# Attention scores from full fp32 operands, in place of three matmuls on split operands

## The chip, the cores and the metric

The kernel runs on one core of one Trainium2 chip. The metric is device time in microseconds (us) of one execution. Five engines work side by side and meet only at semaphores: TensorE (PE in the profile, with PEld for its weight loads), VectorE (DVE), ScalarE (ACT), GpSimd (POOL) and the DMA queue of SyncE (SP).

## The reference

A transformer layer on 16 sequences of 64 tokens, width 512, with 256 context rows for each sequence: cross attention, then a cumulative attention, then a feed-forward part. Only the cross attention is touched:

```
q = qdq(layernorm(x)) @ qdq(wq).T + bq          # int8-rounded operands
k, v = split(ctx @ wkv.T + bkv)
attn = softmax(einsum('bnhd,bmhd->bhnm', q, k) / sqrt(Dh))   # 16 heads of 32
o = einsum('bhnm,bmhd->bnhd', attn, v)
x = x + qdq(o) @ qdq(wp).T + bp
```

The whole layer is computed in float32 precision, and the scores feed an exponential.

## The kernel before

The attention runs in 64 steps `u = 4*b + g`, for sequence `b` (0 to 15) and group `g` of four heads. Eight steps (two sequences, 128 tokens) make one token tile `t`. Every engine has its program written out by hand in the order of these steps, and waits on semaphores for the others.

TensorE does in step `u`, in this order: the scores of `u` (`ps_s`, line 590), the transposes of the probabilities of `u-1` (`ps_pt`, line 632), probabilities times values for `u-2` (`ps_o`, line 647), and then a quarter of the key and value projection of the next sequence (`ps_kv`, lines 149 to 151: 12 matmuls of 256 columns for a key group, 6 of 512 columns for half a value block). Some steps have more at their end: `spread` (line 529, a matmul of `ones` with four diagonal matrices `diag`, in steps 0 and 5), `turn_x` (536, 537), `project_q` (545), the turning of the output weight (522) and of the output codes (375), and the output projection (387).

Matmuls are precise here by splitting: an operand of float32 is kept as a high part rounded to the type fp32r and a low part, the remainder, also fp32r, and a product is the sum of three fp32r matmuls, low*high + high*low + high*high (`split3`, lines 149 to 151). The scores do the same by hand. For a group of four heads the contraction is 128 rows long (4 heads of 32); it is cut in two tiles of 64 rows (`i` = 0 and 1, two heads each), and `qd` holds the queries on a block diagonal, so that one tile gives the scores of two heads for 64 tokens: 128 output rows, 256 key columns, its own PSUM bank. So a step has three times two matmuls of 64 rows.

The parts come about as follows. ScalarE evicts the key projection with its bias to `k_h` (`key_hi`, line 704), then VectorE reads the same PSUM bank again and writes the remainder `k_l` (`key_lo`, line 869). For the queries ScalarE makes `q_f`, spreads it to `qd_h` in four instructions of 32 rows (`queries_high`, line 726), and VectorE (sequences 0 and 1, line 942) or GpSimd (the others, line 473) writes the remainder `qd_l`, four instructions again. The scores wait for `s_klo` and `s_qd`.

VectorE does in step `u`: the maximum of the scores (`nmax`, line 994), `key_lo` for the next sequence, then whatever is due in that step: the query of the next tile, statistics, the int8 codes of the output weight (lines 973 to 983, steps 4 to 13), of the attention output, and the divisions by the sums of the exponentials. ScalarE does in step `u`: the copy of the turned probabilities `pT` (804), the two exponentials (`probs`, 797, behind `nmax`), `key_hi`, every other step `value` (709), and what is due. In step 11 that is, behind `value`, the rounding of the last rows of the output weight (`near_output_weight`, lines 814 and 816), for which VectorE waits in the same step. TensorE's scores of `u` wait for the exponentials of `u-1`, since both use the banks `ps_s`.

Of the kernel before, what the change touches and what calls it, by code (L numbers as in the profile page):

```python
# [16 lines left out]
ALU = mybir.AluOpType  # L17
# [24 lines left out]
def block_program(nc, a, out):  # L42
# [212 lines left out]
    c_raw = sb(pa, "c_raw", [P, 2, KC, M])  # L255
    k_h = sb(pa, "k_h", [P, 2, G, M], F32R)
    k_l = sb(pa, "k_l", [P, 2, G, M], F32R)
    v_sb = sb(pa, "v_sb", [P, 2, 2, D])
    q_t = sb(pa, "q_t", [P, G, P])
    q_f = sb(pa, "q_f", [P, G, P])  # L260
    qd_h = sb(pa, "qd_h", [P, 2, G, 2, P], F32R)
    qd_l = sb(pa, "qd_l", [P, 2, G, 2, P], F32R)
    nmax = sb(pa, "nmax", [P, 2, 2])
# [42 lines left out]
    s_kt = sem("s_kt")  # L306
    s_khi = sem("s_khi")
    s_klo = sem("s_klo")
    s_vps = sem("s_vps")
# [4 lines left out]
    s_qf = sem("s_qf")  # L314
    s_qh = sem("s_qh")
    s_qd = sem("s_qd")
# [109 lines left out]
    def attention_gpsimd(pool):  # L426
# [40 lines left out]

        def queries_low(b):
            pool.wait_ge(s_qh, 4 * (b + 1))
            for j in range(4):  # L470
                r = slice(32 * j, 32 * j + 32)
                c = slice(N * (j % 2), N * (j % 2) + N)
                pool.tensor_tensor(qd_l[r, b % 2, :, j // 2, c], q_f[r, :, b % 2 * N:(b % 2 + 1) * N],  # L473
                                   f32(qd_h[r, b % 2, :, j // 2, c]), ALU.subtract).then_inc(s_qd, 1)
            pool.wait_ge(s_qd, 4 * (b + 1))

        def split_ctx(b):
# [3 lines left out]

        pool.memset(f32(qd_h[:]), 0.0).then_inc(s_qz, 1)
        pool.memset(f32(qd_l[:]), 0.0).then_inc(s_qz, 1)
        pool.wait_ge(s_qz, 2)
        pool.wait_ge(s_const, 16)
# [11 lines left out]
        for b in range(B):  # L497
            t = b // 2
            if b + 2 < B:
                split_ctx(b + 2)  # L500
            if 1 <= b < B - 1:
                queries_low(b + 1)
            if b % 2 == 0:

                if t + 2 < T:
                    normalise(t + 2)
                if t == 0:
                    pool.wait_ge(s_small, 96)
                if t >= 2:
                    pool.wait_ge(s_x1, t - 1)  # L510
                pool.tensor_tensor(xb[:, t % 2], x_sb[:, t], bp_bc[:], ALU.add).then_inc(s_xb, 1)
                pool.wait_ge(s_xb, t + 1)
            elif t + 2 < T:
                quantise(t + 2)

    def attention_tensor(pe):
# [33 lines left out]
        def project_k(b, g):  # L550

            pe.wait_ge(s_csplit, b + 1)
            if b == 0 and g >= 2:
                pe.wait_ge(s_klo, g - 1)
            elif b >= 1:
                pe.wait_ge(s_klo, G * b + g)
            for c in range(KC):
                w = slice(g * P, (g + 1) * P)
                ins = split3(key_bank(b, g), kw_h[:, c, w], kw_l[:, c, w], c_h[:, b % 2, c], c_l[:, b % 2, c],
                             c == 0, c == KC - 1)  # L560
            ins.then_inc(s_kt, 1)
# [13 lines left out]
        def scores(u):  # L575
            b, g = u // G, u % G
            pe.wait_ge(s_klo, u + 1)
            pe.wait_ge(s_qd, 4 * (b + 1))
            if u == LAST + 1:
                pe.wait_ge(s_klo, U)  # L580
                pe.wait_ge(s_vsb, 2 * B)
# [4 lines left out]
            banks = score_banks(u)  # L586
            for n, (q, k) in enumerate(((qd_l, k_h), (qd_h, k_l), (qd_h, k_h))):
                for i in range(2):
                    r = slice(64 * i, 64 * i + 64)
                    ins = pe.matmul(banks[:, i], q[r, b % 2, g, i], k[r, b % 2, g], start=(n == 0), stop=(n == 2))  # L590
            ins.then_inc(s_s, 1)
# [25 lines left out]
        for u in range(U + 2):  # L617
# [5 lines left out]
            if 1 <= u <= U:  # L623

                pe.wait_ge(s_exp, 2 * u)
                if u >= 2:
                    pe.wait_ge(s_ptc, u - 1)
                else:
                    pe.wait_ge(s_klo, G)
                for c in range(2):  # L630
# [61 lines left out]
    def attention_scalar(act):  # L692
# [8 lines left out]

        def key_hi(b, g):
            act.wait_ge(s_kt, G * b + g + 1)
            nc.scalar.activation(k_h[:, b % 2, g], key_bank(b, g), ACT.Identity,  # L704
                                 bias=bk[:, g:g + 1]).then_inc(s_khi, 1)

# [11 lines left out]

        def queries_high(b):
            act.wait_ge(s_qf, G * (b // 2 + 1))  # L720
            if b >= 2:
                act.wait_ge(s_s, G * (b - 1))
            for j in range(4):
                r = slice(32 * j, 32 * j + 32)
                c = slice(N * (j % 2), N * (j % 2) + N)
                nc.scalar.activation(qd_h[r, b % 2, :, j // 2, c], q_f[r, :, b % 2 * N:(b % 2 + 1) * N],  # L726
                                     ACT.Copy).then_inc(s_qh, 1)

# [43 lines left out]
        copy_q(0)  # L772
        key_hi(0, 0)
        copy_x(0)
        key_hi(0, 1)
        value(0, 0)
        near_weight(3)
        copy_q(1)
        key_hi(0, 2)
# [38 lines left out]
        for u in range(U):  # L818
# [47 lines left out]
    def attention_vector(v):  # L866
        def key_lo(b, g):
            v.wait_ge(s_khi, G * b + g + 1)
            v.scalar_tensor_tensor(k_l[:, b % 2, g], key_bank(b, g), bk[:, g:g + 1], f32(k_h[:, b % 2, g]),  # L869
                                   ALU.add, ALU.subtract).then_inc(s_klo, 1)  # L870

        def query(t):
# [57 lines left out]
        def x_scale(t):  # L930
# [4 lines left out]
            v.engine_nop().then_inc(s_xs, 1)  # L935

        def queries_low(b):
            v.wait_ge(s_qh, 4 * (b + 1))
            for j in range(4):
                r = slice(32 * j, 32 * j + 32)  # L940
                c = slice(N * (j % 2), N * (j % 2) + N)
                v.tensor_tensor(qd_l[r, b, :, j // 2, c], q_f[r, :, b * N:(b + 1) * N],
                                f32(qd_h[r, b, :, j // 2, c]), ALU.subtract).then_inc(s_qd, 1)

# [1098 lines left out]
```

## Time and profile before

| what | us |
|---|---|
| median of 3 runs | 822.33 (821.64 to 822.33) |
| profiled execution, its own time | 822.77 |
| its span in the profile | 821.0 |
| TensorE busy | 716.3 (87%) |
| VectorE busy | 528.2 (64%) |
| ScalarE busy | 370.0 (45%) |
| GpSimd busy | 364.2 (44%) |

A busy share is an average over stages that differ. The first scores start at 53.94 us of the span, those of step 17 at 164.83 us, and the attention hands over to the next part at about 400 us; the remaining 421 us hold the cumulative attention and the feed-forward part. The span is 1.8 us shorter than the execution's own time.

### The profile page before, as it was taken

What the parts mean: (1) busy time and instruction counts of PE and PEld (TensorE: products, weight loads), DVE (VectorE), ACT (ScalarE), POOL (GpSimd) and SP (SyncE); (2) the same over time, 40 slices, a digit from 0 to 9 for tenths busy, and PEclk for the clock granted to TensorE, in tenths of its full rate; (3) what the DMA queues carried; (4) which work ended last, traced back from release to release, by engine and by line L of the source; (5) the groups of instructions that cost most, each with busy time, mean ns of one, the idle gap of its engine ahead of it and who ended that gap; (6) DMA issues with size and microseconds to landing.
All of it is one profiled execution on the core that took longest, in us unless ns stands there. A gap on an engine that the chain in (4) does not pass through costs nothing.

```text
span 821.0 us, 12635 instructions
## 1 busy us (share of the span) xinstructions
PE 716.3 (87%) x4746; PEld 574.0 (70%) x4746; DVE 528.2 (64%) x975; ACT 370.0 (45%) x812; POOL 364.2 (44%) x285
## 2 busy tenths in 40 slices
PE   0558887999999999999789998999999999999860
PEld 0447676787878777787577776788888788888630
DVE  6966677656565555545858777354434589666687
ACT  3543755656565656564635656312122233212231
POOL 6442478776767676422100004543534335355003
PEclk9978999999999999999579999999999999999955
DMA  9020000040000000000030002423232222310002
GB/s 346 7 103 26 1 28 27 26 181 27 27 26 28 26 27 28 1 2 1 28 128 0 1 1 74 146 81 115 78 115 77 92 79 99 116 39 1 1 1 103
DMA packets 11230, 47.49 MB, mean 58 GB/s; under 512 B 1889, under 2 KB 2209, under 8 KB 10657
## 3 DMA queue, kind: packets, MB, share of 16 engines
q1 hardware_dynamic: 11168, 46.68, 16.2%
q8 instruction: 38, 0.62, 0.3%
q14 instruction: 24, 0.19, 0.1%
HBM read 44.58 MB, written 2.10 MB: 57 GB/s over the span
## 4 chain that ended last, share of the span: by engine, by line
PE 63%; DVE 25%; ACT 7%; issue 4%; POOL 1%; DMA 1%; DVEq 0%; ACTq 0%
PE ps_qkv L149 9%; PE ps_qkv L150 9%; PE ps_qkv L151 9%; PE ps_kv L149 5%; PE ps_kv L150 4%; PE ps_kv L151 4%; PE ps_pt L632 3%; PE ps_s L590 3%; PE ps_o L647 3%; ACT probs L797 3%; DVE nmax L994 2%; ACT k_h L704 1%; DVE k_l L869 1%; DVE stat L176 1%; DVE o_n L1085 1%
## 5 line engine op out<-in xcount | busy, mean ns | idle before, releaser
L1204 POOL TENSOR_TENSOR parts<-raw,parts 128x1536 fp32r<-128x1536 f32 (+1 forms) x38 | 116.7, 3077 | 164.8 <-ACT parts L1198 164.8
L149 PE MATMUL ps_kv<-parts 128*128 128x256 f32 (+1 forms) x376 | 130.8, 348 | 0.0
L150 PE MATMUL ps_kv<-parts 128*128 128x256 f32 (+1 forms) x376 | 123.7, 329 | 0.0
L151 PE MATMUL ps_kv<-parts 128*128 128x256 f32 (+1 forms) x376 | 122.5, 326 | 0.0
L149 PE MATMUL ps_qkv<-yT_h,parts 128*128 128x512 f32 x256 | 101.7, 397 | 3.7 <-POOL parts L1204 3.4
L151 PE MATMUL ps_qkv<-yT_h,parts 128*128 128x512 f32 x256 | 101.3, 396 | 0.0
L150 PE MATMUL ps_qkv<-yT_l,parts 128*128 128x512 f32 x256 | 101.3, 396 | 0.0
L869 DVE SCALAR_TENSOR_TENSOR k_l<-ps_kv,bk,k_h 128x256 fp32r<-128x256 f32 x62 | 30.0, 484 | 107.5 <-ACT k_h L704 107.3
L1671 ACT ACTIVATE xf<-ps_qkv 128x512 f32<-128x512 f32 x32 | 19.0, 595 | 148.8 <-PE ps_qkv L151 148.8
L1725 DVE TENSOR_TENSOR z<-ps_qkv,xf 128x512 f32<-128x512 f32 x32 | 22.1, 691 | 97.8 <-PE ps_qkv L151 95.6
L797 ACT ACTIVATE probs<-ps_s,nmax 128x256 f32<-128x256 f32 x124 | 57.5, 470 | 46.5 <-DVE nmax L994 45.8
L149 PEld LDWEIGHTS ps_kv<-parts 128*128 128x128 f32 x376 | 74.4, 198 | 5.7 <-issue 0.2
L151 PEld LDWEIGHTS ps_kv<-parts 128*128 128x128 f32 x376 | 74.3, 198 | 5.7
L150 PEld LDWEIGHTS ps_kv<-parts 128*128 128x128 f32 x376 | 74.8, 199 | 2.7
L473 POOL TENSOR_TENSOR qd_l<-q_f,qd_h 32x256 fp32r<-32x256 f32 x56 | 42.1, 751 | 61.4 <-ACT qd_h L726 58.1
L804 ACT ACTIVATE pT<-ps_pt 128x512 f32<-128x512 f32 x64 | 38.0, 594 | 66.0 <-PE ps_pt L632 65.7
L149 PEld LDWEIGHTS ps_qkv<-yT_h,parts 128*128 128x128 f32 x256 | 48.1, 188 | 16.0 <-POOL parts L1204 4.6
L151 PEld LDWEIGHTS ps_qkv<-yT_h,parts 128*128 128x128 f32 x256 | 48.1, 188 | 11.6
L150 PEld LDWEIGHTS ps_qkv<-yT_l,parts 128*128 128x128 f32 x256 | 48.1, 188 | 11.5
L1729 DVE CAST hid_h<-z 128x512 fp32r<-128x512 f32 x32 | 52.7, 1647 | 3.2 <-PE ps_y L151 2.1
L479 POOL TENSOR_TENSOR parts<-c_raw,parts 128x1024 fp32r<-128x1024 f32 x16 | 38.4, 2398 | 33.5 <-ACT parts L700 32.9
L994 DVE TENSOR_REDUCE nmax<-ps_s 128x2 f32<-128x512 f32 x62 | 42.8, 691 | 15.9 <-PE ps_s L590 13.8
(392 smaller groups left out, 1651.5 us busy)
## 6 DMA issues: line engine op xcount, KB each, us to landing
raw<-in_wffn SPq DMA_DIRECT2D x32, 768.0 KB, 4.2
c_raw<-in_ctxT SPq DMA_DIRECT2D x16, 512.0 KB, 3.4
raw<-in_wqkvT SPq DMA_DIRECT2D x1, 3072.0 KB, 12.0
raw<-in_wkvT SPq DMA_DIRECT2D x4, 512.0 KB, 8.4
out<-raw SPq DMA_DIRECT2D x8, 256.0 KB, 2.2
x_sb<-in_x SPq DMA_DIRECT2D x1, 1536.0 KB, 12.5
raw<-in_wq SPq DMA_DIRECT2D x1, 1024.0 KB, 6.5
raw<-in_wp SPq DMA_DIRECT2D x1, 1024.0 KB, 4.6
```

The source lines that it names most:

```text
L149: nc.tensor.matmul(out_ap, ll, rh, start=start, stop=False)
L150: nc.tensor.matmul(out_ap, lh, rl, start=False, stop=False)
L151: return nc.tensor.matmul(out_ap, lh, rh, start=False, stop=stop)
L473: pool.tensor_tensor(qd_l[r, b % 2, :, j // 2, c], q_f[r, :, b % 2 * N:(b % 2 + 1) * N], f32(qd_h[r, b % 2, :, j // 2, c]), ALU.subtract). ...
L479: pool.tensor_tensor(c_l[:, b % 2], c_raw[:, b % 2], f32(c_h[:, b % 2]), ALU.subtract).then_inc(s_csplit, 1)
L590: ins = pe.matmul(banks[:, i], q[r, b % 2, g, i], k[r, b % 2, g], start=(n == 0), stop=(n == 2))
L797: nc.scalar.activation(probs[:, v % 3, i], score_banks(v)[:, i], ACT.Exp, bias=nmax[:, v % 2, i:i + 1], accum_out=sums[:, v // 8 % 2, v // ...
L804: nc.scalar.activation(pT[:, (u - 1) % 2].rearrange("p c n -> p (c n)"), ps_pt[:].rearrange("p c i n -> p (c i n)"), ACT.Copy).then_inc(s_ ...
L869: v.scalar_tensor_tensor(k_l[:, b % 2, g], key_bank(b, g), bk[:, g:g + 1], f32(k_h[:, b % 2, g]), ALU.add, ALU.subtract).then_inc(s_klo, 1)
L994: v.tensor_reduce(nmax[:, u % 2], score_banks(u), X, ALU.max, negate=True).then_inc(s_max, 1)
L1204: ins = nc.gpsimd.tensor_tensor(f_l[:, n % NR, w], f_raw[:, n % NR, w], f32(f_h[:, n % NR, w]), ALU.subtract)
L1729: v.tensor_copy(hid_high(n), hid).then_inc(s_hidh, 1)
```

## The change

The keys and queries are kept as one float32 tensor each (`k_sb`, `qd`) and a score tile is one matmul of float32 operands. `key_hi` becomes `key` and `queries_high` becomes `spread_queries`, with the same instructions to a float32 output; `key_lo` and both `queries_low` go, and so does one of two memsets at the start. What waited for the low parts waits for `s_k` and for `s_qd` from ScalarE.

```diff
-    k_h = sb(pa, "k_h", [P, 2, G, M], F32R)
-    k_l = sb(pa, "k_l", [P, 2, G, M], F32R)
+    k_sb = sb(pa, "k_sb", [P, 2, G, M])
-    qd_h = sb(pa, "qd_h", [P, 2, G, 2, P], F32R)
-    qd_l = sb(pa, "qd_l", [P, 2, G, 2, P], F32R)
+    qd = sb(pa, "qd", [P, 2, G, 2, P])
...
-        def queries_low(b):
-            pool.wait_ge(s_qh, 4 * (b + 1))
-            for j in range(4):
...
-                pool.tensor_tensor(qd_l[r, b % 2, :, j // 2, c], q_f[r, :, b % 2 * N:(b % 2 + 1) * N],
-                                   f32(qd_h[r, b % 2, :, j // 2, c]), ALU.subtract).then_inc(s_qd, 1)
-            pool.wait_ge(s_qd, 4 * (b + 1))
...
-        pool.memset(f32(qd_h[:]), 0.0).then_inc(s_qz, 1)
-        pool.memset(f32(qd_l[:]), 0.0).then_inc(s_qz, 1)
-        pool.wait_ge(s_qz, 2)
+        pool.memset(qd[:], 0.0).then_inc(s_qz, 1)
+        pool.wait_ge(s_qz, 1)
...
-            if 1 <= b < B - 1:
-                queries_low(b + 1)
...
             elif b >= 1:
-                pe.wait_ge(s_klo, G * b + g)
+                pe.wait_ge(s_k, G * b + g)
...
         def scores(u):
             b, g = u // G, u % G
-            pe.wait_ge(s_klo, u + 1)
+            pe.wait_ge(s_k, u + 1)
             pe.wait_ge(s_qd, 4 * (b + 1))
...
-            for n, (q, k) in enumerate(((qd_l, k_h), (qd_h, k_l), (qd_h, k_h))):
-                for i in range(2):
-                    r = slice(64 * i, 64 * i + 64)
-                    ins = pe.matmul(banks[:, i], q[r, b % 2, g, i], k[r, b % 2, g], start=(n == 0), stop=(n == 2))
+            for i in range(2):
+                r = slice(64 * i, 64 * i + 64)
+                ins = pe.matmul(banks[:, i], qd[r, b % 2, g, i], k_sb[r, b % 2, g], start=True, stop=True)
...
-        def key_hi(b, g):
+        def key(b, g):
             act.wait_ge(s_kt, G * b + g + 1)
-            nc.scalar.activation(k_h[:, b % 2, g], key_bank(b, g), ACT.Identity,
-                                 bias=bk[:, g:g + 1]).then_inc(s_khi, 1)
+            nc.scalar.activation(k_sb[:, b % 2, g], key_bank(b, g), ACT.Identity, bias=bk[:, g:g + 1]).then_inc(s_k, 1)
...
-                nc.scalar.activation(qd_h[r, b % 2, :, j // 2, c], q_f[r, :, b % 2 * N:(b % 2 + 1) * N],
-                                     ACT.Copy).then_inc(s_qh, 1)
+                nc.scalar.activation(qd[r, b % 2, :, j // 2, c], q_f[r, :, b % 2 * N:(b % 2 + 1) * N],
+                                     ACT.Copy).then_inc(s_qd, 1)
...
-        def key_lo(b, g):
-            v.wait_ge(s_khi, G * b + g + 1)
-            v.scalar_tensor_tensor(k_l[:, b % 2, g], key_bank(b, g), bk[:, g:g + 1], f32(k_h[:, b % 2, g]),
-                                   ALU.add, ALU.subtract).then_inc(s_klo, 1)
...
-        key_lo(0, 0)
         query_weight_codes(1)
-        key_lo(0, 1)
...
-        queries_low(0)
         for u in range(END):
...
-            if b + 1 < B:
-                key_lo(b + 1, g)
...
             if u == 0:
-                queries_low(1)
                 v.wait_ge(s_dsgn, 1)
```

On VectorE, this is what stands before the change from the first scores' maximum (step 0) to the maximum of step 2; `diag` feeds TensorE's `spread`, `w_max` and `smat` are work on weights that is due in step 1:

```order
L942 TENSOR_TENSOR qd_l<-q_f,qd_h 32x4x64 x4
L994 TENSOR_REDUCE nmax<-ps_s 128x2
L869 SCALAR_TENSOR_TENSOR k_l<-ps_kv,bk,k_h 128x256
L942 TENSOR_TENSOR qd_l<-q_f,qd_h 32x4x64 x4
L987 TENSOR_SCALAR diag<-ident,dsgn 128x128 x4
L176 BN_STATS stat<-x_sb 128x6
L177 BN_AGGR mv<-stat 128x2
L994 TENSOR_REDUCE nmax<-ps_s 128x2
L869 SCALAR_TENSOR_TENSOR k_l<-ps_kv,bk,k_h 128x256
L928 TENSOR_REDUCE w_max<-raw 128x4
L1070 TENSOR_SCALAR smat<-sw_bc,dsgn 128x128 x4
L994 TENSOR_REDUCE nmax<-ps_s 128x2
```

And this is what stands there with the change (line numbers are those of the changed kernel):

```order
L963 TENSOR_REDUCE nmax<-ps_s 128x2
L956 TENSOR_SCALAR diag<-ident,dsgn 128x128 x4
L176 BN_STATS stat<-x_sb 128x6
L177 BN_AGGR mv<-stat 128x2
L963 TENSOR_REDUCE nmax<-ps_s 128x2
L905 TENSOR_REDUCE w_max<-raw 128x4
L1031 TENSOR_SCALAR smat<-sw_bc,dsgn 128x128 x4
L963 TENSOR_REDUCE nmax<-ps_s 128x2
```

The work of a step now stands directly behind the maximum, with no instruction between that needs the key projection of the same step.

On TensorE, before the change, the end of step 0 and the head of step 1:

```order
L529 MATMUL ps_m<-diag,ones 128x128 x4
L590 MATMUL ps_s<-k_h,qd_l 128x256 x2
L590 MATMUL ps_s<-k_l,qd_h 128x256 x2
L590 MATMUL ps_s<-k_h,qd_h 128x256 x2
L632 MATMUL ps_pt<-ident,probs 128x128 x4
```

And with the change:

```order
L513 MATMUL ps_m<-diag,ones 128x128 x4
L573 MATMUL ps_s<-k_sb,qd 128x256 x2
L615 MATMUL ps_pt<-ident,probs 128x128 x4
```

Six matmuls of the type fp32r became two of float32; all else on TensorE stands where it stood.

## Rows read from the trace of the kernel before

**Rows 1.** Stretches: length, each engine's busy time (instructions), granted TensorE clock, DMA
```profile
54.00:163.86 109.86, 93.85 (x792) 77.67 (x792) 72.87 (x152) 59.44 (x154) 67.74 (x68) 0.91 0.06 20
205.25:246.64 41.39, 40.72 (x382) 32.88 (x382) 24.35 (x52) 25.39 (x69) 29.40 (x32) 1.00 0.08 27
111.80:115.00 3.20, 3.20 (x14) 3.10 (x15) 2.81 (x11) 0.43 (x1) 0.29 (x1) 0.50 0.00 0
142.50:145.70 3.20, 3.20 (x27) 2.80 (x26) 2.93 (x5) 2.45 (x6) 1.18 (x1) 0.50 0.00 0
```

**Rows 2.** Waits, 54 to 164 us: who for whom, us in total, times, longest
```profile
DVE k_l L869 <- ACT k_h L704: 28.6, 17, 3.1
...
PE ps_s L590 <- ACT probs L797: 11.4, 8, 3.1
...
PE ps_s L590 <- DVE qd_l L942: 6.2, 1, 6.2
...
PE ps_m L529 <- DVE diag L987: 4.4, 1, 4.4
```

**Rows 3.** Timeline of VectorE, step 5: start, us, instruction, [idle before, releaser]
```profile
93.87 0.69 DVE L994 TENSOR_REDUCE nmax<-ps_s 128x2 f32<-128x512 f32 x1
96.01 0.48 DVE L869 SCALAR_TENSOR_TENSOR k_l<-ps_kv,bk,k_h 128x256 fp32r<-128x256 f32 x1 [1.45 <-ACT k_h L704]
...
100.44 0.69 DVE L994 TENSOR_REDUCE nmax<-ps_s 128x2 f32<-128x512 f32 x1
```

**Rows 4.** Groups by line, VectorE, whole span: busy us, mean ns | idle before
```profile
L869 DVE SCALAR_TENSOR_TENSOR k_l<-ps_kv,bk,k_h 128x256 fp32r<-128x256 f32 x62 | 30.0, 484 | 107.5 <-ACT k_h L704 107.3
```

**Rows 5.** Timeline, 49 to 67 us: before the first scores, and step 0
```profile
50.20 3.48 ACT L726 ACTIVATE qd_h<-q_f 32x256 fp32r<-32x256 f32 x8
52.03 1.76 DVE L942 TENSOR_TENSOR qd_l<-q_f,qd_h 32x256 fp32r<-32x256 f32 x4 [0.85 <-ACT qd_h L726]
...
53.94 0.58 PE L590 MATMUL ps_s<-k_h,qd_l 64*128 64x256 f32 x2 [6.24 <-DVE qd_l L942]
...
58.75 4.26 DVE L942 TENSOR_TENSOR qd_l<-q_f,qd_h 32x256 fp32r<-32x256 f32 x4
...
64.80 2.05 PE L529 MATMUL ps_m<-diag,ones 128*128 128x128 f32 x8 [4.43 <-DVE diag L987]
```

**Rows 6.** Timeline of TensorE, head of a later step (full clock)
```profile
210.95 0.39 PE L590 MATMUL ps_s<-k_h,qd_l 64*128 64x256 f32 x2
211.17 0.28 PE L590 MATMUL ps_s<-k_l,qd_h 64*128 64x256 f32 x2
211.29 0.28 PE L590 MATMUL ps_s<-k_h,qd_h 64*128 64x256 f32 x2
211.50 0.66 PE L632 MATMUL ps_pt<-ident,probs 128*128 128x128 f32 x4
```

**Rows 7.** Single lines, 205 to 247 us: min/median/max ns of one matmul
```profile
L536 PE MATMUL ps_m<-identb,x_code x4: 219/219/229, 215.6 to 215.8; 128*128 128x128 bf16 x4
L537 PE MATMUL ps_m<-x_diag,ones x2: 275/302/328, 215.8 to 216.0; 128*128 128x128 f32 x2
L590 PE MATMUL ps_s<-k_l,qd_h x16: 277/278/279, 206.4 to 242.0; 64*128 64x256 f32 x16
```

**Rows 8.** Timeline of TensorE: 512 columns; float32 at two places (full clock)
```profile
203.91 0.40 PE L150 MATMUL ps_kv<-parts 128*128 128x512 f32 x1
...
204.14 0.39 PE L151 MATMUL ps_kv<-parts 128*128 128x512 f32 x1
...
212.09 0.25 PE L647 MATMUL ps_o<-v_sb,pT 128*64 128x32 f32 x2
...
93.61 1.05 PE L529 MATMUL ps_m<-diag,ones 128*128 128x128 f32 x8
```

**Rows 9.** Timeline, 134 to 142 us: the weight's last rounding, the scores of step 13
```profile
135.17 0.72 ACT L816 ACTIVATE wp_t<-wp_t,magic 128x512 f32<-128x512 f32 x1
...
141.68 0.39 PE L590 MATMUL ps_s<-k_h,qd_l 64*128 64x256 f32 x2 [3.14 <-ACT probs L797]
```

More of the change, by code:

```diff
@@ L306, in block_program @@
     s_kt = sem("s_kt")
-    s_khi = sem("s_khi")
-    s_klo = sem("s_klo")
+    s_k = sem("s_k")
     s_vps = sem("s_vps")
@@ L314, in block_program @@
     s_qf = sem("s_qf")
-    s_qh = sem("s_qh")
     s_qd = sem("s_qd")
@@ L466, in quantise @@
             pool.wait_ge(s_xcode, 2 * t + 2)
-        def queries_low(b):
-            pool.wait_ge(s_qh, 4 * (b + 1))
-            for j in range(4):
-                r = slice(32 * j, 32 * j + 32)
-                c = slice(N * (j % 2), N * (j % 2) + N)
-                pool.tensor_tensor(qd_l[r, b % 2, :, j // 2, c], q_f[r, :, b % 2 * N:(b % 2 + 1) * N],
-                                   f32(qd_h[r, b % 2, :, j // 2, c]), ALU.subtract).then_inc(s_qd, 1)
-            pool.wait_ge(s_qd, 4 * (b + 1))
         def split_ctx(b):
@@ L553, in project_k @@
             if b == 0 and g >= 2:
-                pe.wait_ge(s_klo, g - 1)
+                pe.wait_ge(s_k, g - 1)
             elif b >= 1:
-                pe.wait_ge(s_klo, G * b + g)
+                pe.wait_ge(s_k, G * b + g)
             for c in range(KC):
@@ L576, in scores @@
             b, g = u // G, u % G
-            pe.wait_ge(s_klo, u + 1)
+            pe.wait_ge(s_k, u + 1)
             pe.wait_ge(s_qd, 4 * (b + 1))
             if u == LAST + 1:
-                pe.wait_ge(s_klo, U)
+                pe.wait_ge(s_k, U)
                 pe.wait_ge(s_vsb, 2 * B)
@@ L628, in attention_tensor @@
                 else:
-                    pe.wait_ge(s_klo, G)
+                    pe.wait_ge(s_k, G)
                 for c in range(2):
@@ L717, in query, with spread_queries @@
                                      scale=sws[:, g:g + 1]).then_inc(s_qf, 1)
-        def queries_high(b):
+        def spread_queries(b):
             act.wait_ge(s_qf, G * (b // 2 + 1))
@@ L772, in attention_scalar @@
         copy_q(0)
-        key_hi(0, 0)
+        key(0, 0)
         copy_x(0)
-        key_hi(0, 1)
+        key(0, 1)
         value(0, 0)
@@ L778, in attention_scalar @@
         copy_q(1)
-        key_hi(0, 2)
+        key(0, 2)
         act.wait_ge(s_dsum, 1)
@@ L783, in attention_scalar @@
         copy_q(2)
-        key_hi(0, 3)
+        key(0, 3)
         value(0, 1)
         copy_q(3)
-        act.wait_ge(s_qz, 2)
+        act.wait_ge(s_qz, 1)
         query(0)
-        queries_high(0)
-        queries_high(1)
+        spread_queries(0)
+        spread_queries(1)
         def exponentials(v):
@@ L838, in attention_scalar @@
             if b + 1 < B:
-                key_hi(b + 1, g)
+                key(b + 1, g)
                 if g % 2:
@@ L846, in attention_scalar @@
             if g == 1 and 1 <= b < B - 1:
-                queries_high(b + 1)
+                spread_queries(b + 1)
             if u == 3:
@@ L935, in x_scale @@
             v.engine_nop().then_inc(s_xs, 1)
[L937 to L943, printed above, removed]
         def x_means(w):
@@ L1017, in attention_vector @@
         query_weight_codes(2)
-        key_lo(0, 2)
         query_weight_codes(3)
-        key_lo(0, 3)
         query(0)
```

## The prediction

> **What bounds the kernel now.** I read the busy time by stretches first. In an undisturbed tile of eight steps TensorE is busy 40.72 of 41.39 us at full clock while no other engine passes 30 [rows 1]: there TensorE sets the pace, and what VectorE or GpSimd save is worth at most the 0.67 us that TensorE is idle. Steps 0 to 16 are different: from 54 to 164 us TensorE is busy 93.85 of 109.86 us [rows 1]. The list of waits says for what it stood still there: 11.4 us in 8 waits for the exponentials (`probs`), 4.4 us for `diag`, and 6.2 us ahead of the first scores for `qd_l` [rows 2]. Behind the waits for `probs` stands VectorE, which makes `nmax` too late. Its timeline in step 5 shows why: after `nmax` at 93.87 it does nothing until `k_l` at 96.01, because `k_l` needs ScalarE's `k_h`, which stands behind both exponentials; only then comes the step's own work, and the next `nmax` starts at 100.44 [rows 3]. `k_l` made VectorE wait 28.6 us in 17 steps [rows 2] and 107.5 us in all [rows 4]. So two prices stand against each other: a serial wait on VectorE in a quarter of the attention, and the time of the score matmuls on TensorE in all of it.
>
> **What the change removes.** The terms are made against the profiled execution's own 822.8 us; the median is 0.4 us less.
>
> 1. Ahead of the first scores. ScalarE's spread starts at 50.20; VectorE's first `qd_l` then runs from 52.03 and the scores start at 53.94 [rows 5]. Without `qd_l` they can start when the four copies of sequence 0 are done, about 52.0: -1.9 us. Three `k_l` of 0.48 us [rows 4] also stand between the codes of the query weight on VectorE, and TensorE needs those codes for the queries. I take 0.8 of 1.4 us, since some of it falls into waits; bounds 0 and 1.4. Together -2.7 us.
>
> 2. Step 0. VectorE's second `qd_l` takes 4.26 us from 58.75, and `diag` comes only behind it; TensorE waits 4.43 us [rows 5]. Now `diag` follows `nmax` at once, while TensorE is still in the projection: -4.4 us.
>
> 3. Steps 1 to 16. Without `k_l` the step's own work starts directly behind `nmax`, beside the projection. In step 5 the distance of two `nmax` was 6.57 us, of which 2.14 us up to the start of `k_l` less 0.69 us of `nmax` itself were idle, and 0.4 us was `k_l` [rows 3]: 4.7 us of work remain, less than a step of TensorE (41.39/8 = 5.2 us [rows 1]). So the waits for `probs`, 11.4 us, should go but for one. In step 11 VectorE needs the last rounding of the output weight, which ScalarE does behind `value`, that is at the end of that step's projection. From its end at 135.89 to the scores of step 13 at 141.68, which waited 3.14 us, are 5.8 us [rows 9]; `value` and the two halves of the rounding (0.72 us each) take some 2.3 before that by my estimate, 8.1 us in all, against some 5.9 us (a step of 5.2 and the query projection at the end of step 11, estimated at 0.7) that TensorE has to do until those scores. That leaves a wait of about 2.0 us. -9.4 us.
>
> 4. The clock. Two stretches of 3.2 us at 1.2 GHz (granted 0.50 [rows 1]) follow the steps with the longest waits, and `spread` of step 0 took 2.05 us there and 1.05 us at full clock in step 5 [rows 5, 8]. With TensorE kept busy I expect full clock in these places: -1.6, -1.6 and -1.0, so -4.2 us; bounds 0 and that, for a granted clock is not mine to set.
>
> 5. The undisturbed tiles. The 0.67 us of idle time per tile [rows 1] is again a late `nmax`; four such tiles give -2.6 us.
>
> 6. GpSimd loses 56 subtractions, a memset goes at the start, ScalarE keeps its instructions. GpSimd's other work follows VectorE's and is hidden behind TensorE's steps: nothing. If that cover were gone, the queries of a tile would come late; rival four prices it with the rest.
>
> **What it adds: the price of a float32 score block.** Before, three pairs of matmuls follow each other in 0.22, 0.12 and 0.21 us, 0.55 us from the first score to the next instruction's start [rows 6]. The two matmuls of a pair run side by side, for x2 takes 0.28 us, no more than one of 278 ns [rows 6, 7]. A float32 matmul stands in the trace as two: the four of `spread` are eight [rows 8]. Call each a pass. How long is a pass of 256 columns? A float32 pass of 128 columns lasts at least 275 ns, a bf16 matmul of 128 columns 219 ns, and an fp32r matmul of 256 columns 278 ns [rows 7]: it streams as if it had twice the columns. So a pass of 256 columns should go like 512 of fp32r, which follow each other in 0.23 us [rows 8], 0.115 us more than the 0.12 us of rows 6. Do the passes of the two row tiles run side by side? The nearest row is probabilities times values, float32 in two column tiles: two passes together take 0.25 us, where one pass would [rows 8]. I take that for row tiles too. Then the block is two pair-passes: 0.22 + 0.115 and 0.21 + 0.115, together 0.66 us, +0.11 us a step and +7.0 us in 64, and 0.4 more for the last four steps at half clock.
>
> The bounds. From below: a float32 pass streams like fp32r, and the 0.11 us between `spread`'s passes ((1.05 - 0.27)/7 [rows 8]) is its weight load: 0.22 + 0.21 = 0.43 us, -0.12 a step. From above: no pass beside another, four in a row: 0.335 + 0.23 + 0.23 + 0.325 = 1.12 us, +0.57 a step.
>
> The Trainium skill bears on this with a figure that goes the other way. Its page "Perfetto Trace Analysis", section Engine Utilization, halves TensorE's output rate for FP32_LOW_HIGH; by it the pair of tiles would stream 256 columns at half rate once, like one pass of 0.23 us, and the block would come to the lower bound. The trace does not settle it, but the 275 ns speak against it.
>
> **Sum:** -2.7 - 4.4 - 9.4 - 4.2 - 2.6 + 7.0 + 0.4 = -15.9: 806.9 us for such an execution, 806.5 us for the median.
>
> **The rivals.**
>
> *One: four passes in a row (slower).* The price of the score block decides: above 0.11 + 15.9/64 = 0.36 us a step the gain is eaten. At +0.57 the sum is 0.46 x 64 = 29.4 us worse: 836. For it: no row here shows float32 in row tiles, and each tile's two passes stand together in the program. Against it: the column tiles of rows 8.
>
> *Two: three passes.* The two passes of tile 0 stay in order ahead of those of tile 1, so that only the middle two overlap: 0.335 + 0.23 + 0.325 = 0.89 us, +0.34 a step, 14.7 us worse than forecast: 821.6, no change. Against it: a first pair that starts together [rows 8]. On the page "TensorE: Matmul & The Clock Gate" (Part 3, What overlaps and what doesn't) the Trainium skill says that matmuls start and end strictly in program order, which would make this case.
>
> *Three: the pass is cheap.* The lower bound, 0.23 x 64 = 14.7 us better: 792.
>
> *Four: the early steps stay bound elsewhere.* VectorE beside GpSimd is slower, the queries of the next tile come late, or the clock stays at half: half of the 18.0 us of terms 2 to 4 would stay, 815.9. For it: VectorE is busy 72.87 of 109.86 us there [rows 1], with little room in single steps.
>
> **How the numbers follow.** Forecast 0.59, rival one 0.15, two 0.08, three 0.06, four 0.12. The likeliest case has 801 to 812 for itself. From 797 to 822.5 the range takes in the forecast and rivals four and two, 0.79 of the chance; one and three stay out. 0.2% (1.6 us) is about what a measurement of this kernel can tell from no change. Faster are the forecast, three and four: 0.77; no change is rival two: 0.08; slower is rival one: 0.15.
>
> **What would show it.** Right: the first scores near 51 to 52 us; no wait for `diag`; scores of step 17 some 19 us earlier than before, relative to the span's start; VectorE waiting for scores instead of TensorE for `probs`; a float32 pass near 0.39 us long, in pairs; the block 0.66 us; a tile of eight steps 41.6 us. Wrong: a block near 0.9 or 1.1 us, which makes every step longer and shows in the undisturbed tiles as 44 or 45 us; or waits for `probs` that stay in steps 4 to 13.

## The result and the profile after the change

The changed kernel takes 794.54 us (median of 4 runs, 793.0 to 797.2) against 822.33 us (821.64 to 826.39) of the kernel before: a ratio of 0.9656, 95% interval 0.9615 to 0.9696. The direction was as forecast, and so was the wait that went; the size was not: 806.5 us had been expected, and 794.54 lies below the range's end at 797. The profiled execution took 794.63 us, its span 792.8.

First the view by stretches: length, each engine's busy time (instructions), granted TensorE clock. The rows are steps 0 to 16 from the first scores on, an undisturbed tile of eight steps, and the one place behind step 0 that is still at half clock (the first 3.9 us of step 0 are too).

```profile
48.60:141.54 92.94, 89.93 (x762) 71.33 (x763) 67.01 (x131) 61.59 (x158) 60.16 (x59) 0.96 0.08 26
199.90:241.00 41.10, 41.10 (x372) 31.90 (x370) 22.22 (x45) 25.32 (x69) 24.23 (x23) 1.00 0.08 27
120.90:124.10 3.20, 3.20 (x21) 3.14 (x18) 3.13 (x4) 2.40 (x7) 2.05 (x1) 0.50 0.03 5
```

TensorE is busy 97% of steps 0 to 16, where it was 85% [rows 1]; in the tile its idle time is gone altogether. The waits from 48 to 142 us (who for whom, us in total, times, longest) say the same:

```profile
DVE nmax L963 <- PE ps_s L573: 14.6, 7, 3.7
...
DVE raw L942 <- ACT wp_t L798: 4.4, 1, 4.4
PE ps_s L573 <- ACT qd L708: 4.4, 1, 4.4
...
PE ps_s L573 <- ACT probs L779: 3.0, 1, 3.0
```

Of 11.4 us in 8 waits for `probs` [rows 2] one of 3.0 us is left, the wait for `diag` is not in the list, and now VectorE waits for the scores. Step 5 on VectorE (start, us, instruction) shows what it does instead of waiting for `k_h` [rows 3]:

```profile
76.20 0.69 DVE L963 TENSOR_REDUCE nmax<-ps_s 128x2 f32<-128x512 f32 x1
76.81 0.74 DVE L950 SCALAR_TENSOR_TENSOR raw<-work,w_nl,raw 128x512 f32<-128x512 f32 x1
77.58 0.98 DVE L951 SCALAR_TENSOR_TENSOR raw<-raw,w_inv,work 128x512 f32<-128x512 f32 x1
78.60 0.80 DVE L952 TENSOR_SCALAR raw<-raw 128x512 f32<-128x512 f32 x1
81.32 0.69 DVE L963 TENSOR_REDUCE nmax<-ps_s 128x2 f32<-128x512 f32 x1 [1.92 <-PE ps_s L573]
```

The work on the output weight starts right behind `nmax`, and the next `nmax` waits 1.92 us for its scores; two `nmax` stand 5.12 us apart, where it was 6.57. The start and step 0, against [rows 5]:

```profile
48.60 1.22 PE L573 MATMUL ps_s<-k_sb,qd 64*128 64x256 f32 x4 [4.38 <-ACT qd L708]
...
53.90 1.05 PE L513 MATMUL ps_m<-diag,ones 128*128 128x128 f32 x8
54.88 0.70 PE L573 MATMUL ps_s<-k_sb,qd 64*128 64x256 f32 x4
```

And the score block at full clock, against [rows 6]; then all float32 score matmuls from 200 to 300 us with their min/median/max ns:

```profile
203.33 0.70 PE L573 MATMUL ps_s<-k_sb,qd 64*128 64x256 f32 x4
203.97 0.66 PE L615 MATMUL ps_pt<-ident,probs 128*128 128x128 f32 x4
```
```profile
L573 PE MATMUL ps_s<-k_sb,qd x76: 376/428/480, 203.3 to 295.5; 64*128 64x256 f32 x76
```

Each float32 matmul is two records, so a step has four. In this block the records start at 203.334, 203.341, 203.654 and 203.661 us: two pairs, 7 ns between the tiles of a pair, 0.32 us between the pairs. The first pair's passes last 480 ns, the second's 376. The block is 0.64 us from its first start to the next instruction's, 0.55 before.

Where the time came from, by the starts of the scores in the profiled executions (us; step 56 to the last scores is one column, what follows them another):

| kernel | first scores at | step 0 | 1 to 16 | 17 to 55 | 56 to last scores | behind | span |
|---|---|---|---|---|---|---|---|
| before | 53.94 | 12.84 | 98.06 | 200.49 | 28.60 | 427.03 | 820.95 |
| changed | 48.60 | 6.28 | 86.66 | 199.81 | 25.79 | 425.69 | 792.83 |
| difference | -5.3 | -6.6 | -11.4 | -0.7 | -2.8 | -1.3 | -28.1 |

The prediction's terms laid on the same columns (terms 2 to 4 and 17 steps of price; then term 5 and 39 steps; then 8 steps and the 0.4 us) give -2.7, -16.1 for steps 0 to 16, +1.7, +1.3 and 0.

### The profile page after: what moved, and what is told of

Read it like the earlier page. It is cut to its first block, busy times and chain, and to the rows that moved or that the text cites. A ratio compares the mean times of both kernels' runs of the same rounds, so it can differ in the third digit from the quotient of the medians.

```text
span 792.8 us, 12236 instructions
## 1 busy us (share of the span) xinstructions
PE 708.8 (89%) x4618; PEld 557.9 (70%) x4618; DVE 502.8 (63%) x903; ACT 370.2 (47%) x812; POOL 324.2 (41%) x228
## 4 chain that ended last, share of the span: by engine, by line
PE 82%; DVE 12%; ACT 3%; issue 2%; POOL 1%; DMA 0%; DVEq 0%; ACTq 0%
PE ps_qkv L149 10%; PE ps_qkv L151 9%; PE ps_qkv L150 9%; PE ps_kv L149 9%; PE ps_kv L150 8%; PE ps_kv L151 7%; PE ps_s L573 5%; PE ps_pt L615 5%; PE ps_o L630 4%; PE ps_t L149 1%; PE ps_t L151 1%; PE ps_w L150 1%; PE ps_t L150 1%; PE ps_w L151 1%; PE ps_w L149 1%
## 5 line engine op out<-in xcount | busy, mean ns | idle before, releaser
L149 PEld LDWEIGHTS ps_kv<-parts 128*128 128x128 f32 x376 | 73.3, 195 | 6.2 <-issue 0.7
L151 PEld LDWEIGHTS ps_kv<-parts 128*128 128x128 f32 x376 | 73.2, 195 | 5.6
L150 PEld LDWEIGHTS ps_kv<-parts 128*128 128x128 f32 x376 | 73.6, 196 | 2.7
L149 PEld LDWEIGHTS ps_qkv<-yT_h,parts 128*128 128x128 f32 x256 | 48.1, 188 | 16.1 <-POOL parts L1165 4.6
L573 PE MATMUL ps_s<-k_sb,qd 64*128 64x256 f32 x248 | 44.1, 432 | 8.5 <-ACT qd L708 4.4
L1159 ACT ACTIVATE parts<-raw 128x1536 fp32r<-128x1536 f32 x32 | 47.3, 1479 | 5.1 <-PE ps_y L151 5.1
```

Source lines behind the costliest of these rows:

```text
L149: nc.tensor.matmul(out_ap, ll, rh, start=start, stop=False)
L150: nc.tensor.matmul(out_ap, lh, rl, start=False, stop=False)
L151: return nc.tensor.matmul(out_ap, lh, rh, start=False, stop=stop)
L573: ins = pe.matmul(banks[:, i], qd[r, b % 2, g, i], k_sb[r, b % 2, g], start=True, stop=True)
L1159: nc.scalar.activation(f_h[:, n % NR], f_raw[:, n % NR], ACT.Copy).then_inc(s_fh, 1)
```

## The experiments

Each kernel was timed in three rounds beside the kernel before on the same chip, and the ratio is to that. The kernel before had medians of 821.7, 823.6 and 821.8 us in the three groups of runs (the first four, the next four, the last four).

### The price alone, and the removal alone

Theory: VectorE's wait for `k_h` is what went, and the float32 block costs little. Rival: the float32 scores are themselves the gain. The first kernel keeps every low part of the kernel before and has only the new scores:

```diff
-            for n, (q, k) in enumerate(((qd_l, k_h), (qd_h, k_l), (qd_h, k_h))):
+            for i in range(2):
...
+                ins = pe.matmul(banks[:, i], qd_h[r, b % 2, g, i], k_h[r, b % 2, g], start=True, stop=True)
```

> The kernel before with only the scores changed: one float32 matmul per row tile from k_h and qd_h, which are kept in float32; the low parts are still made and still waited for, though no product uses them. Theory A (the trace after: a score block of 0.63 us against 0.55): TensorE pays 0.085 us in each step that it bounds, some 48 of 64, and little in steps 0 to 16 where it waits anyway: 822.3 + 4 to 5.4 = 826 to 828 us. Rival B (the price is hidden or given back by the clock): 822 us or less.

Measured: 823.79 us (821.09 to 825.2), ratio 1.0026 [1.0003, 1.005], between A and B, and hardly a change. In its profiled execution the last scores start 3.5 us later (397.46 us, 393.93 before): steps 1 to 16 are 2.4 us longer, steps 17 to 55 2.3, the last ones 1.0 shorter (step 62, ahead of the last scores, takes 1.81 us at full clock for 2.98 at half). So the float32 scores alone make nothing faster, and cost less than A had.

The second is the changed kernel with three fp32r matmuls put back, two of which read tiles of zeros, so that TensorE's work is the old one and nobody makes low parts. Its scores leave out the low parts' products, so it serves for timing alone:

```diff
-                ins = pe.matmul(banks[:, i], qd[r, b % 2, g, i], k_sb[r, b % 2, g], start=True, stop=True)
+            for n, (q, k) in enumerate(((qd_z, k_sb), (qd, k_z), (qd, k_sb))):
+                    ins = pe.matmul(banks[:, i], q[r, b % 2, g, i], k[r, b % 2, g], start=(n == 0), stop=(n == 2))
```

> The changed kernel with the scores as three pairs of fp32r matmuls, the two cross products from tiles of zeros that are set once at the start: the low parts' contribution is left out, their work is gone, and TensorE's score block costs what it did before. Theory A: 64 x 0.085 = 5.4 us less than the changed kernel, 789 us. Rival B (TensorE's price does not reach the end): 794 us, like the changed kernel.

Measured: 792.62 us (790.7 to 794.31), ratio 0.9661 [0.9635, 0.9686], not to be told from the changed kernel's 0.9656: by the ratio that is B, and A's 789 us is not reached. Its trace shows a smaller price than A had: the last scores start 3.8 us earlier than in the changed kernel (363.37 us for 367.14). In it the four undisturbed tiles (steps 24 to 55) take 161.97 us, 164.92 before and 164.40 in the changed kernel:

```profile
174.57:336.54 161.97, 161.70 (x1525) 131.42 (x1528) 84.43 (x168) 101.47 (x273) 82.12 (x77) 1.00 0.06 21
```
```profile
176.95:341.35 164.40, 164.40 (x1466) 127.61 (x1464) 83.65 (x168) 101.36 (x273) 80.48 (x75) 1.00 0.06 21
```

So the removal is worth 2.95 us in these tiles, and the float32 block takes back 2.43, that is 0.076 us a step.

### One low part kept: keys everywhere, queries everywhere

The changed kernel, with `key_lo` kept as it was (nothing reads `k_l`, but the scores wait for it), and another with both `queries_low` kept:

```diff
+            if b + 1 < B:
+                key_lo(b + 1, g)
```

> The changed kernel with k_l made on VectorE for every key group, at its old places, and waited for as before (no product uses it). Theory A (k_l costs in four places: 1 to 2 us before the first scores, 9 to 14 in steps 0 to 16, 2 to 3 in the undisturbed tiles, 4 in the last steps): 811 to 817 us. Rival B (k_l matters only in the early steps, and the rest of the extra gain is clock and chance): 804 to 808 us.

> The changed kernel with qd_l made again by VectorE (sequences 0 and 1) and GpSimd (the others) and waited for as before (no product uses it). Theory A: 1.7 us before the first scores, 4.4 in step 0 and up to 2 of clock after that wait, nothing from GpSimd: 800 to 803 us. Rival B (GpSimd's subtractions also hold up VectorE, which they run beside): 804 us or more.

Measured: 821.89 us with `k_l`, ratio 1.0011 [0.9991, 1.0032]; 809.17 us with `qd_l`, ratio 0.9849 [0.9819, 0.9879]. Both theories had the first far too low, and the second is as B had it. The run with the new scores and both low parts is the first of the section above, so that the four kernels form a square (us; the steps from the profiled executions):

| low parts kept | median | first scores at | step 0 | 1 to 16 | 17 to 55 | 56 to last scores |
|---|---|---|---|---|---|---|
| both | 823.79 | 53.81 | 12.84 | 100.45 | 202.79 | 27.58 |
| `k_l` | 821.89 | 51.86 | 8.13 | 99.31 | 206.08 | 28.02 |
| `qd_l` | 809.17 | 50.38 | 10.35 | 94.31 | 199.81 | 25.78 |
| none (the changed kernel) | 794.54 | 48.60 | 6.28 | 86.66 | 199.81 | 25.79 |

From the first row, to drop `qd_l` alone saves 2 us at most, to drop `k_l` alone 15, and to drop both 29. In steps 1 to 16 each holds up steps in which the other had been hidden behind it. In steps 17 to 55 `qd_l` costs nothing, but `k_l` alone costs more than both together, which no hiding explains. The next five runs look for where.

### The keys' low part by place

`k_l` kept for sequences 1 to 4 (made in steps 0 to 15), 5 to 14, and 15 alone (made in steps 56 to 59):

> The changed kernel with k_l made again for sequences 1 to 4 alone, that is on VectorE in steps 0 to 15. Making it everywhere cost 27 us over the changed kernel. Theory A (k_l costs by its place in VectorE's order, and each place is paid on its own): 14 to 15 us of it are here, as the steps of that run show (107.4 us from step 0 to 17 against 92.9): 808 to 810 us. Rival B (a stall early is caught up by the clock or by later steps): 800 us or less.

> The changed kernel with k_l made again for sequences 5 to 14, steps 16 to 55, where TensorE is busy nearly all the time. Theory A: a late maximum once in a tile of eight steps, 1.2 to 1.4 us in each of five tiles: +6 us, 800 to 801 us. Theory of the prediction (a late maximum of 0.65 us in four tiles): +2.6 us, 797 us. Rival B (VectorE is not the bound there): no change, 794.5 us.

> The changed kernel with k_l made again for sequence 15 alone, steps 56 to 59. Theory A (VectorE's order makes the last steps late, from 56 on): 1.0 us in steps 56 to 59 and 1.3 to 1.8 behind, +2.5 us, 797 us. Prediction (the last steps only pay TensorE's price, k_l is hidden there): no change, 794.5 us.

| `k_l` kept for | us | ratio [interval] | first scores at | step 0 | 1 to 16 | 17 to 55 | 56 to last scores | behind |
|---|---|---|---|---|---|---|---|---|
| 1 to 4 | 811.22 | 0.9866 [0.9813, 0.9918] | 48.61 | 8.15 | 99.18 | 199.81 | 25.79 | 424.76 |
| 5 to 14 | 801.36 | 0.9754 [0.9701, 0.9808] | 50.77 | 6.23 | 86.92 | 207.49 | 27.17 | 426.78 |
| 15 | 800.0 | 0.9728 [0.9682, 0.9775] | 48.69 | 6.21 | 86.73 | 199.81 | 28.80 | 426.56 |

Early, A's account fits (14.4 us in steps 0 to 16) and the time is a little above it; in the middle the time is A's; at the end it is above both theories: the profiled execution, the shortest of its four, is 4.0 us longer than the changed kernel's, the median 5.5, and the rest was not located.

The early steps are the prediction's term 3: `k_l` brings back the two waits of [rows 2] (waits of this kernel from 48 to 165 us),

```profile
DVE k_l L865 <- ACT k_sb L699: 27.7, 16, 2.9
...
PE ps_s L585 <- ACT probs L791: 10.8, 7, 3.1
```

and 12.5 us in steps 1 to 16; in step 0 it brings back 1.9. In the middle (this execution took 807.15 us, the longest of its four, and its first scores came 2.2 us late by one more collision of the kind in the last section) it costs 7.7 us in steps 17 to 55: 5.5 in the last steps of four tiles, 6.44 us long where the changed kernel has 5.06, and 1.5 in step 32, which runs in part at half clock. That is not what the change saved there, for with both low parts kept the last step takes 5.61 us. VectorE in such a step, with `k_l` alone, then with both:

```profile
176.54 1.40 DVE L145 TENSOR_SCALAR work<-work 128x512 f32<-128x512 f32 x1
```
```profile
199.58 0.72 DVE L145 TENSOR_SCALAR work<-work 128x512 f32<-128x512 f32 x1
```

Without `qd_l` GpSimd is earlier, and another of its instructions (1.60 us from 176.05 on) runs beside this one. In the changed kernel it takes 1.40 us too, but there its step has room for it. So of the 1.38 us a step some 0.8 arise from dropping `qd_l` while `k_l` stays, and 0.55 are `k_l`'s in the company that it had.

And in the last steps, for which the prediction had only TensorE's price, it costs 3.0 us up to the last scores. VectorE there with `k_l` of the last sequence, and without:

```profile
360.69 0.69 DVE L982 TENSOR_REDUCE nmax<-ps_s 128x2 f32<-128x512 f32 x1
362.83 0.48 DVE L865 SCALAR_TENSOR_TENSOR k_l<-ps_kv,bk,k_sb 128x256 fp32r<-128x256 f32 x1 [1.45 <-ACT k_sb L699]
363.24 0.68 DVE L363 TENSOR_REDUCE o_max<-work 128x1 f32<-128x512 f32 x1
...
365.15 0.69 DVE L982 TENSOR_REDUCE nmax<-ps_s 128x2 f32<-128x512 f32 x1
```
```profile
357.42 0.69 DVE L963 TENSOR_REDUCE nmax<-ps_s 128x2 f32<-128x512 f32 x1 [1.23 <-PE ps_s L573]
358.03 0.68 DVE L356 TENSOR_REDUCE o_max<-work 128x1 f32<-128x512 f32 x1
...
362.31 0.69 DVE L963 TENSOR_REDUCE nmax<-ps_s 128x2 f32<-128x512 f32 x1 [2.39 <-PE ps_s L573]
```

With `k_l`, `o_max` and its followers start 2.55 us behind the start of `nmax` in place of 0.61, and the next `nmax` runs straight behind them without a wait; without, it waits 2.39 us for the scores. Steps 60 to 63 have no projection to cover a late `nmax`, and that of step 59 no longer suffices, so TensorE waits: scores of steps 60 and 62 of the changed kernel with the last `k_l`,

```profile
362.58 0.70 PE L585 MATMUL ps_s<-k_sb,qd 64*128 64x256 f32 x4 [0.72 <-ACT probs L791]
...
367.04 1.23 PE L585 MATMUL ps_s<-k_sb,qd 64*128 64x256 f32 x4 [1.59 <-ACT probs L791]
```

the second of them at half clock (1.23 us for 0.70). Of the 3.0 us, 1.4 lie in step 62, and they are the clock's: the kernel with `k_l` of 5 to 14, which makes none here, has the same step at half clock (3.19 us), and the one with both low parts has it at full (1.81). Why the clock falls there in some of them was not found. The 1.6 us of steps 56 to 61 are `k_l`'s (1.8 with both low parts kept).

### The queries' low part by engine

`qd_l` kept on VectorE for sequences 0 and 1 alone, and on GpSimd for the others alone (the lines of the second):

```diff
+            if 1 <= b < B - 1:
+                queries_low(b + 1)
```

> The changed kernel, with the low part of the queries written for sequences 0 and 1 on VectorE, as before (nothing reads it, but the scores wait for it). Theory A (the prediction's terms 1 and 2: 1.9 us ahead of the first scores, 4.3 us in step 0, nothing else): 800.7 us where the changed kernel takes 794.5, ratio 0.973 to the kernel before. Theory B (a delay at the start makes room for the rest, as steps 1 to 17 have slack): under 2 us in all, up to 797 us, ratio 0.969.

> The changed kernel, with the low part of the queries written for sequences 2 to 15 on GpSimd, as before (nothing reads it, but the scores wait for it). Theory A (the prediction's term 6: GpSimd's 56 subtractions are hidden behind TensorE's steps): 794.5 us, ratio 0.966 to the kernel before. Theory B (they hold up the normalised rows of the next tile, for which VectorE's query waits ahead of nmax, and slow VectorE's instructions beside them): steps 7, 8 and 13 longer by 1.3 to 2.8 us each, as in the run that kept all of the low part, and 801 to 803 us, ratio 0.975.

Measured: 803.6 us, ratio 0.9775 [0.9734, 0.9816], on VectorE; 801.77 us, ratio 0.9753 [0.9698, 0.9807], on GpSimd. On VectorE step 0 is 9.98 us long (6.28 without) and step 1 5.32 (4.04): term 2, as A had it. The time is 3 us above A's 800.7; some 2 of them lie ahead of the first scores, at 53.25, and are another matter (last section). On GpSimd steps 7 and 8 last 7.90 and 7.82 us, where the changed kernel has 5.06 and 4.81, and step 13, at half clock, 7.80 for 6.54. The times are B's; the mechanism is simpler than B's. GpSimd's own rows, then TensorE's scores of step 8, then the stretch behind them:

```profile
86.89 2.38 POOL L484 TENSOR_TENSOR parts<-c_raw,parts 128x1024 fp32r<-128x1024 f32 x1
89.35 3.86 POOL L478 TENSOR_TENSOR qd_l<-q_f,qd 32x256 fp32r<-32x256 f32 x4
```
```profile
93.47 0.92 PE L599 MATMUL ps_s<-k_sb,qd 64*128 64x256 f32 x4 [2.77 <-POOL qd_l L478]
```
```profile
93.80:100.40 6.60, 6.60 (x40) 5.41 (x37) 1.24 (x5) 3.07 (x8) 5.58 (x7) 0.50 0.01 4
```

The subtractions stand behind the split of the context rows, the scores of the next tile wait 2.77 us for them, and for 6.6 us after that wait TensorE has half its clock. So the 56 subtractions that the prediction counted as nothing were nothing only as long as `k_l` made these steps long: with both kept, steps 7 and 8 take 7.55 and 6.58 us, with `k_l` of sequences 1 to 4 alone 7.53 and 6.58.

### A version that is faster than both

The one wait for `probs` that is left is that of the scores of step 13. ScalarE's last rounding of the output weight is issued in step 11 and ends at 112.56 us, in the time of step 12; VectorE has stood still for it, and its `nmax` of step 12 comes behind the work that follows (VectorE, then TensorE):

```profile
112.60 1.09 DVE L942 SCALAR_TENSOR_TENSOR raw<-wp_t,w_nh,raw 128x512 f32<-128x512 f32 x1 [4.38 <-ACT wp_t L798]
```
```profile
119.22 0.70 PE L573 MATMUL ps_s<-k_sb,qd 64*128 64x256 f32 x4 [3.01 <-ACT probs L779]
```

The rounding was put a step earlier:

```diff
-    NEAR_AT = (3, 4, 8, 11)
+    NEAR_AT = (3, 4, 8, 10)
```

> The changed kernel with the last rounding of the output weight on ScalarE in step 10 in place of step 11, so that VectorE need not wait for it in step 11. Theory A (the wait of 3.0 us ahead of the scores of step 13, and the half clock after it, are what is left of the early waits): -3.0 us and 0 to 1.7 us of clock, 790 to 791.5 us. Rival B (VectorE's own work in steps 10 to 13 makes that maximum late anyway): -1 us or nothing, 793.5 to 794.5 us.

Measured: 791.15 us (789.98 to 793.57), ratio 0.9625 [0.9575, 0.9676], as A had it. Steps 12 and 13 take 4.82 and 5.06 us in place of 7.90 and 6.54, no wait for `probs` is left up to step 55 and, behind step 0, no stretch at half clock (VectorE, then TensorE):

```profile
108.90 0.74 DVE L942 SCALAR_TENSOR_TENSOR raw<-wp_t,w_nh,raw 128x512 f32<-128x512 f32 x1
```
```profile
116.90 0.70 PE L573 MATMUL ps_s<-k_sb,qd 64*128 64x256 f32 x4
```

The last kernel adds a new order at the start, whose reason stands in the last section: VectorE subtracts the mean from x while it waits for ScalarE's root, and GpSimd's first four subtractions wait until VectorE has `x_rstd`.

```diff
         x_means(FIRST)
+        dve.link(v.tensor_scalar(d_first, x_sb[:, 0], nmean[:, 0:1], None, ALU.add))
         x_deviations(FIRST)
...
+        pool.wait_ge(s_sd, 1)
         for c in range(KC):
             pool.wait_ge(s_kwh, c + 1)
```

> The changed kernel with the last rounding of the output weight in step 10 in place of 11, and two changes at the start: GpSimd's four subtractions for the key weight are held until VectorE has x_rstd, and VectorE subtracts the mean from x ahead of them, while it waits for ScalarE's root. Theory A (collision of VectorE with GpSimd): the subtraction takes 0.5 us in place of 2.6, the first scores come near 46.5 us, and the run takes 2 us less than with the rounding moved alone (791.2 us, ratio 0.9625), so ratio 0.960, with a smaller scatter of the runs. Theory B (the instruction behind it is stretched in its place, or TensorE's key weight comes late): first scores at 48.6 us, ratio 0.9625.

Measured: 787.84 us (786.76 to 787.99), ratio 0.9582 [0.9542, 0.9621], the fastest of all, and its runs lie within 1.3 us of each other where those of the kernel without it spread over 3.6. The first scores come at 47.22 us (48.74 without), short of the 46.5 expected: in this execution x arrived 0.28 us later. The two intervals overlap, so that the step from the one to the other rests on the trace.

## Why the prediction was right in kind and short in size

By its own steps, on the profiled executions (-28.1 us, -15.9 forecast):

1. Ahead of the first scores, -2.7: measured -5.3. With `qd_l` gone the scores wait for ScalarE's copies, as expected, 4.38 us for 6.24. Of the 2.6 us beyond the term, 1.9 were no part of the change: the kernel before with an accident of two engines at 10 us moved (last section) starts its scores at 52.07. Part of the rest is the `k_l` of sequence 0, for which 0.8 was taken: the run that keeps every `k_l` starts its scores 1.1 us later than the one that keeps 5 to 14, and both have the same accident.
2. Step 0, -4.4 for `diag`: the wait is gone, but its cause was half told. The second `qd_l` alone, kept on VectorE, makes TensorE wait 2.27 us for `diag` and `k_l` alone 0.50; only one behind the other make 4.43. The step is 6.6 us shorter, since it also has less time at half clock; `qd_l` kept on VectorE brings back 3.7 us in it and 1.3 in the next, `k_l` 1.9.
3. Steps 1 to 16, -9.4: right. One wait for `probs` stayed, where and why it was said to (3.0 us, 2.0 forecast), and `k_l` kept in these steps alone brings 10.8 us of the 11.4 back.
4. The clock, -4.2: right but for one place. The stretches at 111.7 and 142.4 us [rows 1] have a follower at 120.9, behind the wait that stayed; with that wait gone (rounding a step earlier) it is gone too. `spread` of step 0 takes 1.05 us.
5. The undisturbed tiles, -2.6 (four times 0.67 is 2.7): right, 2.95 us by the kernel that has the removal alone. **What failed is the reach that this step gave it**: outside the four tiles it counted nothing for the steps from 17 on. The last eight were forecast 1.3 us longer, with the last four taken at half clock as before, and are 2.8 us shorter. Of that, 1.6 us lie in steps 56 to 61, where `k_l` made `nmax` late with too little or no projection to cover it; the run that keeps `k_l` of sequence 15 alone gives 1.6 back there. The other 1.2 are step 62, at full clock (1.81 us) where it was at half (2.98); that this is `k_l`'s doing is not shown. What follows the last scores was 1.3 us shorter besides, 425.69 us; as the kernels here, which all have the same code there, took between 424.18 and 427.03 us for it, that is put down to nothing.
6. GpSimd's subtractions, nothing: right for the kernel before and wrong for the changed one. They would have become the next wait, worth 7 us (801.77 against 794.54), had they stayed. That the term came out was luck: they went too.
7. The score block, +7.0 and +0.4: the two pair-passes were the right picture (0.32 us between the pairs, 0.335 forecast; 0.64 us in all, 0.66 forecast), the price came out at 0.076 us a step in the undisturbed tiles, not 0.11: over 64 steps 4.9 us, 2.5 less than the term, and 3.8 up to the last scores by the run that has the removal alone. The 0.4 for half clock in the last four steps was not due, as they ran at full clock. Alone, in the kernel before, it made the last scores 3.5 us later and the median 2.

So of the 12.3 us that were missed, 4.1 lie in the last eight steps, 1.3 behind them, 2.6 at the start, 2.4 in steps 17 to 55 (1.3 of them the price: 39 steps by 0.11 less 0.076) and 1.9 in steps 0 to 16. All five have the same sign, and the range had no bound for the first three: its lower end, 797, lay only 4 us below the likeliest case's own range, so that sizes which all fell short together went past it.

The rivals: four passes in a row (1.1 us) and three (0.9 us) are refuted by the block of 0.64 us. For the second the forecast had set beside it what the Trainium skill says on its page "TensorE: Matmul & The Clock Gate", Part 3, that matmuls start and end in program order; the records here show both tiles' first passes starting 7 ns apart and ahead of both second ones, which agrees with that rule if the passes stand in that order in the program, a thing the trace does not tell. Rival three gave almost the measured time, 792, by luck, for its mechanism is not there: its block was to be 0.43 us. The figure for the output rate that the forecast had set beside its bounds, as it was read there, came to the same; the measured 0.64 us decides against that reading. Rival four is refuted by the early steps, at 97% busy.

## What to carry to other kernels

A serial wait on an engine that is not the bottleneck is priced at every place where its delay has no cover, above all in the last steps of a loop, where the long work that hides it has run out. When two waits overlap, what removing them is worth depends on the order: here `qd_l` alone was worth 2 us beside `k_l` and 15 without it. So ask of each piece that a change removes what it costs in the kernel before and what it would cost in the kernel after. A piece put back alone can also meet new company, as `k_l` did in the middle, so that its price there is more than the change ever saved. Before a difference of some 2 us at the start is laid to a change, look there for short instructions that lasted as long as a long one of another engine.

## What the runs showed of the hardware that was not expected

An instruction of VectorE of a few columns can last as long as one of GpSimd beside it. In the kernel before, VectorE at 10 us, and GpSimd at the same time (four instructions of 2.3 us each):

```profile
10.30 0.16 DVE L962 TENSOR_TENSOR sd<-sd,rs 128x2 f32<-128x2 f32 x1
10.49 2.33 DVE L133 TENSOR_SCALAR x_nh<-sd 128x2 fp32r<-128x2 f32 x1
12.86 2.26 DVE L134 SCALAR_TENSOR_TENSOR x_nl<-sd,x_nh 128x2 f32<-128x2 f32 x1
15.15 0.17 DVE L964 RECIPROCAL x_rstd<-sd 128x2 f32<-128x2 f32 x1
```
```profile
10.45 9.25 POOL L488 TENSOR_TENSOR parts<-raw,parts 128x1024 fp32r<-128x1024 f32 x4 [6.17 <-ACT parts L758]
```

The same two instructions take 0.17 us at 8.53 us, and each of the long ones ends where one of GpSimd's ends. In the changed kernel x arrived 0.27 us earlier, these two had started before GpSimd did (10.22 and 10.42 us for 10.54) and kept their length, and one other instruction was caught instead, which takes 0.47 us in the kernel before:

```profile
15.21 2.58 DVE L867 TENSOR_SCALAR xb<-x_sb,nmean 128x512 f32<-128x512 f32 x1
```

That is two collisions of 2.2 us against one of 2.1. It differs between executions of the same code: the kernel with `k_l` of 5 to 14 starts as the changed one does and had one more. In the kernel before it was tried by holding GpSimd back until VectorE has `x_rstd`:

> The kernel before, with GpSimd's four subtractions for the key weight held until VectorE has x_rstd. Theory A (an instruction of VectorE on SBUF alone that starts beside a two-input instruction of GpSimd ends only with it): the two small instructions that took 2.33 and 2.26 us from 10.49 us take 0.17, the subtraction of the mean from x (0.47 us before) now falls beside GpSimd and takes up to 2.6 us, and the first scores come 2.0 to 2.4 us earlier, near 51.7 us; the run takes about 820 us where the kernel before takes 822. Theory B (the 2.3 us were those instructions' own, or GpSimd's later start costs TensorE the key weight): the first scores stay at 53.9 us or come later, 822 to 824 us.

Measured: the trace is A's, with 0.17 and 0.16 us for the two, the collision moved to the subtraction, and the first scores at 52.07 us, 1.9 earlier, of which 0.25 is an earlier arrival of x:

```profile
10.25 0.17 DVE L133 TENSOR_SCALAR x_nh<-sd 128x2 fp32r<-128x2 f32 x1
10.46 0.16 DVE L134 SCALAR_TENSOR_TENSOR x_nl<-sd,x_nh 128x2 f32<-128x2 f32 x1
...
15.73 2.58 DVE L891 TENSOR_SCALAR xb<-x_sb,nmean 128x512 f32<-128x512 f32 x1
```

The time is 821.31 us (820.12 to 824.38), ratio 0.9998 [0.9977, 1.0019]: no gain that the runs can tell, where A had 820. Some executions of the kernel before may escape the collision too (its 13 runs went from 819.31 to 826.22 us), but that was not profiled. With that subtraction taken ahead of GpSimd as well, in the last kernel, it takes 0.49 us:

```profile
7.01 0.49 DVE L972 TENSOR_SCALAR xb<-x_sb,nmean 128x512 f32<-128x512 f32 x1
```

Instructions that read PSUM, and reductions, ran beside GpSimd at their usual length (`nmax` 0.69 us, the reciprocal above 0.17). The Trainium skill has a rule for this on its page "SBUF — State Buffer", section "SBUF: two separate sides": VectorE and GpSimd share a pair of ports as an exclusive lock, which whichever starts first holds for its whole instruction, and VectorE needs it for two inputs from SBUF (against an instruction of GpSimd that reads SBUF) or in a two-port mode. The rows above agree with it as far as they go: the reductions kept their length, and the two that in the changed kernel had started before GpSimd did were not held up. That `x_nh` and `xb`, with one input from SBUF each, ran in a two-port mode is not to be seen in them.
